# Eight layers on one core: another order of queries and keys in layer 2, paired value matmuls in layer 6, split gathers, and a new instruction order

**Profile.** The page is one execution under the profiler, slowest core; times in us unless marked ns, Lnnn a source line. Parts: engine busy times, 40 slices in busy tenths (PEclk is TensorE's granted clock), DMA queues, the critical chain, the costliest instruction groups (busy, mean ns, idle before and its releaser), DMA issues. The chain is left out here.

```text
span 1949.8 us, 28461 instructions
## 1 busy us (share of the span) xinstructions
PE 1510.7 (77%) x9958; PEld 1191.3 (61%) x9958; DVE 1003.5 (51%) x3000; ACT 879.1 (45%) x2482; POOL 399.3 (20%) x388
## 2 busy tenths in 40 slices
PE   5583979679888786888979777798796968888660
PEld 5483747467567473766667556585674847656660
DVE  5534575751457566633474756325656575145224
ACT  1131555645535455554344655535264564553220
POOL 2304051410011415100011432100205051001015
PEclk7687979889898887989879788898987988889795
DMA  9273000000000000000000000000000000000761
GB/s 365 85 282 153 2 1 1 1 1 1 1 1 8 5 1 1 1 1 0 1 8 5 1 1 1 1 1 1 8 1 5 1 1 1 1 1 6 235 202 55
DMA packets 36077, 70.50 MB, mean 36 GB/s; under 512 B 4960, under 2 KB 25056, under 8 KB 34912
## 3 DMA queue, kind: packets, MB, share of 16 engines
q1 hardware_dynamic: 23936, 58.32, 8.4%
q0 software_dynamic: 3072, 6.30, 1.0%
q10 hardware_dynamic: 8928, 4.07, 0.7%
HBM read 49.40 MB, written 19.27 MB: 35 GB/s over the span
## 5 line engine op out<-in xcount | busy, mean ns | idle before, releaser
L684 PE MATMUL P<-scr 128*128 128x64 f32 (+4 forms) x2112 | 267.1, 342 | 4.7 <-DVE scr L1695 2.5
L684 PE MATMUL P<-opr 128*128 128x256 f32 (+1 forms) x896 | 209.0, 331 | 41.4 <-ACT opr L1397 24.1
L684 PE MATMUL P<-scr,resident 128*128 128x256 f32 (+2 forms) x1200 | 233.3, 348 | 7.5 <-ACT scr L1465 5.2
L2380 POOL TENSOR_TENSOR rstd<-ve,const 128x2 f32<-128x2 f32 x64 | 45.1, 704 | 908.2 <-DVE ve L1830 877.3
L684 PEld LDWEIGHTS P<-scr,resident 128*128 128x128 f32 (+1 forms) x1200 | 197.5, 196 | 31.7 <-ACT scr L1465 7.3
L684 PEld LDWEIGHTS P<-opr 128*128 128x128 f32 x896 | 156.7, 218 | 94.9 <-issue 65.9
L684 PEld LDWEIGHTS P<-scr 128*128 128x128 f32 (+2 forms) x2112 | 181.5, 153 | 52.9 <-issue 16.5
L684 PE MATMUL P<-resident,shT 128*128 128x512 f32 x192 | 114.3, 737 | 41.3 <-ACT P L1425 19.6
L1968 DVE CUSTOM_DVE_ANT_0 scr<-P,const,tiny 128x128 f32<-128x128 f32 (+1 forms) x256 | 95.5, 413 | 78.4 <-PE P L684 78.1
L1454 ACT ACTIVATE scr<-scr,tiny 128x128 f32<-128x128 f32 (+1 forms) x256 | 114.1, 447 | 42.5 <-DVE tiny L1968 41.6
L684 PE MATMUL P<-resident,scr 128*128 128x128 f32 (+1 forms) x916 | 122.0, 279 | 14.0 <-DVE scr L2021 7.2
(11 more groups left out here) (233 smaller groups left out, 2743.7 us busy)
## 6 DMA issues: line engine op xcount, KB each, us to landing
resident<-in_l SPq DMA_DIRECT2D x39, 384.0 KB, 4.3
resident<-in_l SPq DMA_DIRECT2D x23, 578.0 KB, 6.4
rows<-resident SPq DMA_DIRECT2D x4, 2688.0 KB, 29.6
scr<-rows ACTq DMA_DIRECT2D x62, 64.0 KB, 4.2
rows<-scr SPq DMA_DIRECT2D x62, 64.0 KB, 4.0
resident<-in_l SPq DMA_DIRECT2D x1, 3114.0 KB, 11.1
resident<-in_l SPq DMA_DIRECT2D x1, 2816.0 KB, 18.3
small<-in_small SPq DMA_DIRECT2D x1, 2588.0 KB, 15.0
```

Source lines behind the costliest of these rows:

```text
L684: return pe.matmul(out_, lhsT, rhs, start=start, stop=stop)
L2380: g.tensor_tensor(rstd[s][:, :], ve[s][:, :], C("mhalf", 0, 2), ALU.pow).then_inc(rstd_ready[s], 1)
```

**Starting point.**

| | before |
|---|---|
| median of three runs | 1951.33 us |
| the profiled execution | 1951.81 us |
| its span in the trace | 1949.8 us |
| TensorE matmul busy | 1510.7 us (77%), 9958 instructions |
| VectorE busy | 1003.5 us (51%) |
| ScalarE busy | 879.1 us (45%) |
| GpSimd busy | 399.3 us (20%) |
| mean granted TensorE clock | 0.856 |

**Reference program.**

```python
# layer 2: 16 heads of 8; query and key each are a plain part plus a rotated part
ct_q = x @ Wd_q_w + Wd_q_b
query = heads(ct_q @ Wu_q_w + Wu_q_b) + heads(_rope(ct_q @ Wq_r_w + Wq_r_b, cos, sin))
ct_kv = x @ Wd_kv_w + Wd_kv_b
key = heads(ct_kv @ Wu_k_w + Wu_k_b) + heads(_rope(x @ Wk_r_w + Wk_r_b, cos, sin))
value = heads(ct_kv @ Wu_v_w + Wu_v_b)
out = softmax(query @ key.T / scale) @ value            # then @ Wo_w + Wo_b
...
# layer 6: 16 heads of 64; causal sums, no softmax
q, k = tanh(query @ W_Q) * (PI / 4), tanh(query @ W_K) * (PI / 4)
V = einsum('btd,hde->bthe', query, W_V)
heads = cos(q) * cumsum(cos(k) * V) + sin(q) * cumsum(sin(k) * V)
denom = cos(q) * cumsum(cos(k)) + sin(q) * cumsum(sin(k)) + EPS
out = einsum('deh,bthe->btd', W_O, heads / denom)
```

**Patch.**

- Layer 2: VectorE rotates and splits the query first, then adds the value bias, then rotates and splits the key; before, it rotated key, then query, and split both together. TensorE stacks the queries as soon as they are split and the values are out of their bank, and the keys as a step of its own. Queries go to banks 3 and 1, keys to banks 2 and 0. ScalarE copies the stacks out in the new order.
- Layer 4: the same banks, and stacking in two steps.
- Layer 6: the values of two heads are one step with one signal. Its matmuls run token half by token half with the heads alternating, where each head's two halves stood together.
- Start: GpSimd issues the first turn's four gathers, then its first normalization and preparation, and the other twelve later. The loads of two weight regions wait for the first four gathers.
- All tables of places are new.

```diff
@@ SyncE @@
             blocks(0, BLOCKS1)
+            sp.wait_ge(s_gathered[0], 64)
             sp.dma_start(region_b, l3_in).then_inc(s_wb, 16)
             sp.dma_start(region_a, l5_in).then_inc(s_wa, 16)
@@ TensorE @@
-                def stack(s, full):
-                    for w, (hi, lo, names) in enumerate(((0, 1, ("sel_kh", "sel_kl")), (2, 3, ("sel_qh", "sel_ql")))):
-                        for b in range(2):
-                            bank = P[s][2 * w + b]
...
+                def stack(s, w, full):
+                    hi, lo, names = ((0, 1, ("sel_kh", "sel_kl")), (2, 3, ("sel_qh", "sel_ql")))[w]
+                    for b in range(2):
+                        bank = P[s][STACKED[w][b]]          # STACKED = ((2, 0), (3, 1))
...
-                def l6_values(s, h):
-                    p = h // 2
-                    pe.wait_ge(l6_atd[s], l6_atd.at(c, h))
-                    if p > 1 and h % 2 == 0:
+                def l6_values(s, p):
+                    pe.wait_ge(l6_atd[s], l6_atd.at(c, 2 * p + 1))
+                    if p > 1:
                         pe.wait_ge(l6_ot[s], l6_ot.at(c, p - 2))
-                    o, a = P[s][2 + p % 2][64 * (h % 2):64 * (h % 2) + 64, :], l6_at[s][:, h % 4, :]
-                    mm(o[:, 0:256], l6_v[s][:, 0, 64 * h:64 * h + 64], a[:, 0:256], True, False)
-                    mm(o[:, 128:256], l6_v[s][:, 1, 64 * h:64 * h + 64], a[:, 256:384], False, True).then_inc(l6_o[s], 1)
+                    for t in range(2):
+                        for h in (2 * p, 2 * p + 1):
+                            o, a = P[s][2 + p % 2][64 * (h % 2):64 * (h % 2) + 64, :], l6_at[s][:, h % 4, :]
+                            ins = mm(o[:, 128 * t:256], l6_v[s][:, t, 64 * h:64 * h + 64], a[:, 256 * t:256 + 128 * t], t == 0, t == 1)
+                    ins.then_inc(l6_o[s], 1)
...
-                pe.wait_ge(l2_split[s], l2_split.at(c))
+                pe.wait_ge(l2_split[s], l2_split.at(c, 0))
                 pe.wait_ge(l2_vs[s], l2_vs.at(c))
-                stack(s, st_full)
+                stack(s, 1, st_full)
+                yield
+                pe.wait_ge(l2_split[s], l2_split.at(c, 1))
+                stack(s, 0, st_full)
...
-                    if h > 1:
-                        l6_values(s, h - 2)
+                    if h > 1 and h % 2:
+                        l6_values(s, (h - 3) // 2)
@@ VectorE @@
-                def l2_kq(s):
+                def l2_q(s):
+                    dve.wait_ge(l2_qp[s], l2_qp.at(c))
+                    yield from rope(s, P[s][3], P[s][0][:, 0:256], "l2_qrb", "l2_qrsb", "l2_qcb", 1, None)
+                    split(s, 1)
+                def l2_k(s):
                     dve.wait_ge(l2_kp[s], l2_kp.at(c))
-                    yield from rope(s, P[s][2], P[s][0][:, 256:512], "l2_krb", "l2_krsb", "l2_kcb", 0, l2_qp)
-                    yield from rope(s, P[s][3], P[s][0][:, 0:256], "l2_qrb", "l2_qrsb", "l2_qcb", 1, None)
-                    split(s).then_inc(l2_split[s], 1)
+                    yield from rope(s, P[s][2], P[s][0][:, 256:512], "l2_krb", "l2_krsb", "l2_kcb", 0, None)
+                    split(s, 0)
...
@@ GpSimd @@
-            for c in range(TURNS):
-                gather(0, c)
+            gather(0, 0)
...
                 l2_prepare(s)
+                yield
+                if c == 0 and s == 0:
+                    for n in range(1, TURNS):
+                        gather(0, n)
```

More of the change, by code:

```diff
@@ L116 @@
     (
-        -0.60, 1.56, 7.02, 7.09, 41.72, 42.14, 42.47, 72.48, 86.43, 100.95, 101.09, 101.09, 178.05, 180.44, 180.48, 181.29, 181.33, 198.27, 200.33,
-        246.52, 246.52, 246.56, 246.56, 339.48, 340.52, 410.30,
-    ),
-    (
-        1.54, 1.70, 37.90, 43.06, 43.06, 72.39, 72.45, 100.93, 100.93, 101.07, 176.31, 176.31, 180.46, 180.46, 181.31, 181.32, 181.35, 198.84, 204.51,
-        246.54, 246.54, 246.78, 306.03, 339.50, 408.47, 411.40,
+        -4.01, -3.09, 74.52, 75.13, 75.42, 75.42, 76.94, 77.32, 79.35, 79.35, 82.68, 155.00, 167.24, 179.44, 179.44, 182.24, 182.24, 188.48, 188.48,
+        189.55, 190.49, 190.49, 241.47, 243.30, 248.60, 259.37, 336.49,
+    ),
+    (
+        71.06, 74.50, 74.54, 75.22, 76.92, 76.92, 77.29, 79.33, 81.21, 81.21, 155.14, 177.36, 177.36, 179.46, 179.46, 182.83, 182.83, 188.99, 188.99,
+        190.47, 241.45, 241.45, 248.46, 248.51, 259.36, 336.22, 336.92,
     ),
@@ L254, in shape_constants @@
     return c, cr, x.reshape(128, 512)
+STACKED = ((2, 0), (3, 1))
 SHARED = {
@@ L526, in build @@
         s_last_var, s_last_rstd, s_last = sem("s_last_var"), sem("s_last_rstd"), sem("s_last")
-        l2_ct, l2_cts, l2_kp, l2_qp, l2_split, l2_v, l2_vs, l2_xb = (signal(n) for n in
+        l2_ct, l2_cts, l2_kp, l2_qp, l2_split, l2_v, l2_vs, l2_xb = (signal(n, 2 if n == "l2_split" else 1) for n in
             ("l2_ct", "l2_cts", "l2_kp", "l2_qp", "l2_split", "l2_v", "l2_vs", "l2_xb"))
@@ L555, in build @@
         l6_vp, l6_va = signal("l6_vp", 4), signal("l6_va", 4)
-        l6_qm, l6_a, l6_atd, l6_o, l6_ot = signal("l6_qm", 16), signal("l6_a", 16), signal("l6_atd", 16), signal("l6_o", 16), signal("l6_ot", 8)
+        l6_qm, l6_a, l6_atd, l6_o, l6_ot = signal("l6_qm", 16), signal("l6_a", 16), signal("l6_atd", 16), signal("l6_o", 8), signal("l6_ot", 8)
         l7_lg, l7_lgb, l7_pr = (signal(n) for n in ("l7_lg", "l7_lgb", "l7_pr"))
@@ L810, in l2_up @@
                     ins.then_inc(l2_v[s], 1)
-                def stack(s, full):
-                    for w, (hi, lo, names) in enumerate(((0, 1, ("sel_kh", "sel_kl")), (2, 3, ("sel_qh", "sel_ql")))):
-                        for b in range(2):
-                            bank = P[s][2 * w + b]
-                            for j in (2 * b, 2 * b + 1):
-                                o = bank[:, 256 * (j % 2):256 * (j % 2) + 256]
-                                mm(o, CR(names[0], j), parts[s][:, hi, :], True, False)
-                                ins = mm(o, CR(names[1], j), parts[s][:, lo, :], False, True)
-                            ins.then_inc(full[s], 1)
+                def stack(s, w, full):
+                    hi, lo, names = ((0, 1, ("sel_kh", "sel_kl")), (2, 3, ("sel_qh", "sel_ql")))[w]
+                    for b in range(2):
+                        bank = P[s][STACKED[w][b]]
+                        for j in (2 * b, 2 * b + 1):
+                            o = bank[:, 256 * (j % 2):256 * (j % 2) + 256]
+                            mm(o, CR(names[0], j), parts[s][:, hi, :], True, False)
+                            ins = mm(o, CR(names[1], j), parts[s][:, lo, :], False, True)
+                        ins.then_inc(full[s], 1)
                 def l2_scores(s, i, j):
@@ L1228, in sequence @@
                 pe.wait_ge(l4_vd[s], l4_vd.at(c))
-                stack(s, l4_stf)
+                stack(s, 1, l4_stf)
+                yield
+                stack(s, 0, l4_stf)
                 yield
@@ L1377, in keep_stacks @@
                         act.wait_ge(st_full[s], st_full.at(c, n))
-                        dst = (kst if n < 2 else qst)[s]
+                        dst, bank = ((qst, kst)[n // 2][s], P[s][STACKED[1 - n // 2][n % 2]])
                         nc.scalar.copy(dst[:, 2 * (n % 2):2 * (n % 2) + 2, :],
-                                       P[s][n][:, :].rearrange("p (j n) -> p j n", j=2)).then_inc(st_in[s], 1)
+                                       bank[:, :].rearrange("p (j n) -> p j n", j=2)).then_inc(st_in[s], 1)
                 def masked(s, i, name, stacked, done, last=None):
@@ L1483, in l4_keep_stacks @@
                         act.wait_ge(l4_stf[s], l4_stf.at(c, n))
-                        dst = (kst if n < 2 else qst)[s]
+                        dst, bank = ((qst, kst)[n // 2][s], P[s][STACKED[1 - n // 2][n % 2]])
                         nc.scalar.copy(dst[:, 2 * (n % 2):2 * (n % 2) + 2, :],
-                                       P[s][n][:, :].rearrange("p (j n) -> p j n", j=2)).then_inc(l4_stin[s], 1)
+                                       bank[:, :].rearrange("p (j n) -> p j n", j=2)).then_inc(l4_stin[s], 1)
                 def l4_square(s, i, j):
@@ L1537, in l6_keep_o @@
                 def l6_keep_o(s, p):
-                    act.wait_ge(l6_o[s], l6_o.at(c, 2 * p + 1))
+                    act.wait_ge(l6_o[s], l6_o.at(c, p))
                     if p == 0:
@@ L1856, in rope, with split @@
                     link(v.tensor_tensor(at_kq[s][:, w, :], t[:, 3 * w + 2, :], t[:, 3 * w + 1, :], ALU.add))
-                def split(s):
-                    for w in range(2):
-                        ins = v.tensor_copy(parts[s][:, 2 * w, :], at_kq[s][:, w, :])
-                    link(ins)
-                    for w in range(2):
-                        ins = v.tensor_tensor(parts[s][:, 2 * w + 1, :], at_kq[s][:, w, :], f32(parts[s][:, 2 * w, :]), ALU.subtract)
-                    return ins
-                def l2_kq(s):
+                def split(s, w):
```

(16 more changed lines are left out.)

**Effect.** Faster: a run takes 4.1% less time than it did.

| | before | after |
|---|---|---|
| median of three runs | 1951.33 us | 1870.99 us (1867.7 to 1871.94) |
| ratio, 95% interval | | 0.959 (0.956 to 0.962) |
| profiled execution, its span | 1951.81, 1949.8 us | 1867.7, 1865.2 us |
| TensorE matmul busy | 1510.7 us | 1445.2 us |
| mean granted TensorE clock | 0.856 | 0.876 |

A forecast was written before the change was run, and what follows sets the result against it. Most gain was expected in layer 6, where TensorE has almost no gaps. Layer 6's 34 us, the start's 8 and layer 2's 2 summed to 44 us off, so 1907 us, range 1884 to 1932.

The forecast's parts named there:

- two heads' value matmuls in layer 6 overlap: Layer 6: heads writing different partition halves overlap; alternating a pair's heads makes this the rule, 34 us for four turns.
- that frees some 10 us of TensorE; mask and copies then come closer to the limit, so I count 8.5 us for a turn: Layer 6: twelve of 16 pairs a turn each give back about 0.8 us; 8.5 us counted, 34 us for four turns.
- the 1.5 us taken off: Layer 6: some 10 us of TensorE freed, only 8.5 us a turn counted, as mask and copies come closer to the limit.
- by alternating the two heads: Layer 6: alternating the two heads of a pair makes the overlap the rule; about 0.8 us for each of twelve pairs.
- The start: First turn's start: earlier power and held-back weight loads, saved once, 8 us in the sum.
- The 6.3 us of the power behind twelve gathers: Start: variance ready at 168.75, power only at 175.03 behind twelve gathers not needed by the first turn; 6.3 us saved once.
- another 2 us: Start: VectorE waited until 167.07 for the first gathers; holding the weight loads back may save 2 us.
- The order of the other stages: Layers 2 and 4: new order gives 2 us in all from layer 2, nothing from layer 4.
- 0.5 us for a turn: Layer 2: TensorE idled 1.97 us ahead of stacking; queries stacked earlier, keys later; 0.5 us a turn, 2 us in all.
- neutral: Layer 4: its new order neither gains nor loses time.
- The strongest way to be slower: Other stages: each engine waits for the other stream, 14 us a turn, ending at 1963 us; slower had chance 0.04.

**Why the prediction was wrong.**

The forecast was faster, by 44 us to 1907 us with a range from 1884 us; it became 1870.99 us. The direction and the main mechanism were right, the sum was too small. In the traces the span falls by 84.6 us: by 40.2 us with the paired values alone, by another 6.7 us when the new start is added, and by 37.7 us with the rest of the change. The prediction had counted 34, 8 and 2 us for these.

**Main cause: two heads' value matmuls in layer 6 overlap.** The prediction read from the trace of before that heads on different halves of the partitions overlap where they stand next to each other, and counted 34 us. The pairing alone, put into the kernel before, took 38.7 us off (1950.03 to 1911.32 us), and 41.8 us in layer 6's stage. In the kernel after with both heads of a pair written to the same half (it leaves out the sums over the two token halves; instructions, their order and the waits are the same), the time rose by 42.2 us, to 1913.16 us. So some 40 of the 80 us are this overlap, and it is the halves that make it: a pair takes 0.80 us with them and 1.45 us without. The Trainium skill's page "TensorE: Matmul & The Clock Gate", section "Part 3: Packing small matmuls — row/col tiling", says that small matmuls placed on different tiles of the array run at the same time, and that a tile's column follows from where the output starts. The trace agrees, with 0.80 against 1.45 us.

**The size of that term: "that frees some 10 us of TensorE; mask and copies then come closer to the limit, so I count 8.5 us for a turn".** The pairing alone gave 10.4 us for a turn (41.8 by four), 34 us counted against 41.8 in the stage. Worked out from the starts in TensorE's timeline, first values to output projection of the first turn, the value matmuls took 13.9 us in place of 24.8, so the 10 us freed were about right (10.9). TensorE then waited 1.9 us for the mask, close to the 1.5 us taken off; with the new places it waits 0.2 us. What the count left out is the rest, some 1.4 us in other matmuls of the stage. The scores are among them: a head's scores take 0.37 us where they stand alone, and 1.10 us for four heads in a row, as in the timeline of the kernel after:

```profile
522.23 1.14 PE L688 MATMUL P<-opr 128*128 128x256 f32 x8
523.33 0.87 PE L688 MATMUL P<-scr 128*64 128x256 f32 x8
```

That the scores are all of the 1.4 us was not shown. The prediction also thought of alternation as the condition ("by alternating the two heads"); with the instructions head by head inside the step the time was the same, 1870.9 us.

**The start: 8 us counted, 11.8 us at the first power, 6.7 us at the end.** The first power is where GpSimd's part of the first normalization starts. The 6.3 us of the power behind twelve gathers were right (6.2). The landing of the first gathers was put at "another 2 us" and is 5.5 us: 1.6 us after the last issue where it had been 7.1. Without the wait that holds the two weight loads back, the landing was 7.3 us again, so these loads delay it. The Trainium skill's page "DMA: Bandwidth & Descriptors", section "Issuing engines are not separate DMA queues", says that transfers started from different engines run on the same 16 DMA engines and interleave; the 7.3 us with the loads against 1.6 us without them fit that. But the prediction took the path as one that hands every microsecond on. It does not: with the loads not held back the first power came 5.7 us later behind the first gather and the end 3.0 us later; and the new start on top of the pairing moved the first power by 11.3 us and the span by 6.7 us, since layers 2 and 3 of the first turn took 5.3 us longer, at a lower granted clock in part of layer 2.

**The order of the other stages: counted with 2 us, measured with some 30 us.** This is the step that failed and put the time out of the range: with the pairing and the new start alone the kernel took 1903.46 us (where the kernel before took 1943.91 us on the same chip), inside the range and near the forecast. The prediction gave layer 2 "0.5 us for a turn", called layer 4 "neutral", and had the new instruction order only as a way to become slower. Against the kernel before with the pairing alone, the kernel after is shorter by 6.9 us in layer 2, 2.8 in layer 3, 6.8 in layer 4, 1.2 in layer 5, 7.7 in layer 6, 3.3 between turns and 2.0 at the end, 30.7 us in all, against the 2 us of the prediction's sum.

A good part of it is not waiting but goes with the clock that TensorE was granted. From the kernel before with pairing and new start to the kernel after, the busy time of the same 9958 matmuls falls from 1466.0 to 1445.2 us, 20.8 of the 37.7 us between the two spans, and the mean granted clock rises from 0.856 to 0.876. Layer 4 shows it best. Busy times of its second turn, first with pairing and new start on the old places, then after (start and end, length, busy time of each engine with instructions, granted clock, DMA share, GB/s):

```profile
808.90:850.00 41.10, 31.48 (x314) 24.06 (x314) 12.37 (x50) 21.72 (x36) 3.99 (x8) 0.77 0.00 1
```

```profile
793.90:833.50 39.60, 29.09 (x316) 22.66 (x316) 12.04 (x50) 21.45 (x36) 3.99 (x8) 0.89 0.01 1
```

The matmuls take 2.4 us less at a granted clock of 0.89 in place of 0.77, and the time beside them grows from 9.6 to 10.5 us: in this turn layer 4's gain lies in matmuls at a higher clock and not in waits. The prediction had no term for the clock.

The other 16.9 us are less idle time of TensorE, by the traces 7.6 us in layer 2, 5.8 in layer 6 and 4.7 in layer 3, while layer 4 has 3.6 more. Single waits moved by more than that. In the trace of before TensorE waited 55.3 us in twelve places of layer 3 for VectorE's rotations. The rows of waits, before and then after (engine and line, what it waited for, us in total, times, longest):

```profile
PE P L921 <- DVE scr L1958: 55.3, 12, 9.9
...
PE P L684 <- ACT P L1425: 19.6, 12, 2.4
```

```profile
PE P L688 <- ACT P L1436: 50.8, 12, 6.9
...
PE P L925 <- DVE scr L1970: 32.3, 8, 4.5
```

The wait for the rotations (scr) fell by 23 us, but the wait for ScalarE to be done with a bank (P) rose by 31 us: here the new order moves waits as much as it removes them, and layer 3 gives only 2.8 us. With keys ahead of queries again in the kernel after, the time was 1874.7 us, still 28.8 us below the old places with pairing and new start on the same chip. So queries ahead of keys are not what carries these 30 us; whether the new places do it alone, or also the stacking in two steps, was not separated, and why the granted clock is higher stays open.

The strongest way to be slower, an order that makes the engines wait in the other stages, did not come true in sum: none of the layers from 2 to 6 takes longer than before.

**What to carry to other kernels.**

Where a matmul fills only 64 of the output partitions, put one next to it that writes the other 64: look in the trace for places where like instructions take half the time by accident, and count what it would give if it were the rule, on the engine that fills the stage. What the other engines take back can't be read from their busy time: VectorE and ScalarE were busy for some 14 us of that stage's stretch in both cases, and TensorE waited 1.9 us for the mask with the old places and 0.2 us with the new. And a new instruction order has a size of its own, in either direction, part of it in the granted clock: it can't be read from the edits, so the range has to hold it.

**What the runs showed of the hardware that was not expected.**

TensorE overlaps the two heads of a pair even when the program has them one behind the other. In a kernel that differs from the one after only in this order, the even head's 256-column and 128-column matmuls (two instructions each) stand ahead of the odd head's, yet two 256-column records start in the first 0.1 us. Timeline of TensorE in that window, and then in the kernel with both heads on one half:

```profile
517.42 0.44 PE L688 MATMUL P<-scr 128*64 128x256 f32 x2
```

```profile
522.35 0.43 PE L688 MATMUL P<-scr 128*64 128x256 f32 x1
```

On one half a single record starts in that time. From 517.42 to 517.90 us in the first kernel, TensorE's instructions by group (count, busy us, mean ns, idle us before) are four values of 256 columns and none yet of 128:

```profile
L688 PE MATMUL P<-scr 128*64 128x256 f32 x4 | 0.7, 404 | 0.0
L688 PE MATMUL P<-opr 128*128 128x128 f32 x1 | 0.2, 222 | 0.0
```

The second row is a score of another head that was still running. The even head has only two instructions of 256 columns, so the other two are the odd head's, begun before the even head's second matmul. That fits the pair's 0.81 us, which an order of starts as in the program would not give. The Trainium skill's page "TensorE: Matmul & The Clock Gate", section "Part 3: Packing small matmuls — row/col tiling", has matmuls start and end strictly in program order; the measurement differs here.
